# Attention stage of a graph kernel: VectorE's weighing split six and two around the scans, node matrix and pad fill moved

**Profiler page.** The page is one execution under the profiler, slowest core; times in us unless marked ns, Lnnn a source line. Parts: engine busy times, 40 slices in busy tenths (PEclk is TensorE's granted clock), DMA queues, the critical chain, the costliest instruction groups (busy, mean ns, idle before and its releaser), DMA issues. The chain is left out here.

```text
span 2899.5 us, 39432 instructions
## 1 busy us (share of the span) xinstructions
PE 2394.8 (83%) x9168; PEld 1178.6 (41%) x9246; DVE 2492.5 (86%) x3377; ACT 2061.6 (71%) x5972; POOL 1826.8 (63%) x1772
## 2 busy tenths in 40 slices
PE   4487888888888888888888857999999479999991
PEld 3243443333333333333443454444444234444440
DVE  6598999899999999989999876888888558888884
ACT  3587888888888888888888644666666156666661
POOL 7777777777777777771111044777775367777743
PEclk7699999999999999999999956999999679999995
DMA  1233233333333333332222134434332033333320
GB/s 38 78 95 97 86 95 101 95 97 98 101 94 101 91 88 100 99 92 74 66 67 66 50 110 109 105 101 101 104 99 86 25 97 94 94 89 91 93 77 20
DMA packets 171077, 250.95 MB, mean 87 GB/s; under 512 B 48039, under 2 KB 119808, under 8 KB 170690
## 3 DMA queue, kind: packets, MB, share of 16 engines
q1 hardware_dynamic: 108376, 194.96, 20.5%
q0 software_dynamic: 62560, 54.61, 10.0%
HBM read 166.04 MB, written 83.27 MB: 86 GB/s over the span
## 5 line engine op out<-in xcount | busy, mean ns | idle before, releaser
L761 POOL DMA_INDIRECT record<-in_x,edge_in x757 | 849.5, 1122 | 230.7 <-issue 229.2
L1706 POOL DMA_INDIRECT got<-projected,message_at x720 | 694.8, 965 | 284.0 <-issue 218.5
L923 PE MATMUL banks<-pair,same_node 128*128 128x512 f32 x1722 | 815.6, 602 | 0.0
L828 ACT ACTIVATE pair<-banks,runs 128x32 f32<-128x32 f32 x3936 | 724.6, 336 | 70.3 <-PE banks L935 70.3
L1739 PE MATMUL banks<-hot,x_parts 128*128 128x512 bf16 x2730 | 644.8, 380 | 34.7 <-ACT hot L1773 29.9
L1011 DVE TENSOR_TENSOR pair<-banks,runs 128x1536 f32<-128x1536 f32 x246 | 430.2, 1749 | 9.8 <-PE banks L944 9.6
L1739 PEld LDWEIGHTS banks<-hot,x_parts 128*128 128x128 bf16 x2808 | 276.5, 102 | 381.0 <-issue 124.0
L923 PEld LDWEIGHTS banks<-pair,same_node 128*128 128x128 f32 x1722 | 322.8, 193 | 254.7 <-issue 244.1
L1769 ACT ACTIVATE distance<-layer_facts,minus_line 128x1024 bf16<-128x1024 f16 x312 | 341.0, 1140 | 26.6 <-DMA layer_facts<-fact_table 23.4
L1839 DVE SCALAR_TENSOR_TENSOR typed<-layer_facts,group_no,banks 128x512 f32<-128x512 uint8 x312 | 233.2, 747 | 135.3 <-PE banks L1747 127.8
L776 POOL DMA_INDIRECT runs<-records,facts x123 | 132.6, 1078 | 310.6 <-DVE pair L1011 281.0
(11 more groups left out here) (349 smaller groups left out, 2876.8 us busy)
## 6 DMA issues: line engine op xcount, KB each, us to landing
layer_facts<-fact_table SPq DMA_DIRECT2D x156, 512.0 KB, 3.7
row_sums<-stored SPq DMA_DIRECT2D x123, 256.0 KB, 2.0
records<-record SPq DMA_DIRECT2D x32, 816.0 KB, 4.4
row_facts_at<-row_table SPq DMA_DIRECT2D x123, 128.0 KB, 3.0
row_peaks<-run_rows SPq DMA_DIRECT2D x123, 128.0 KB, 2.8
record<-in_x,edge_in POOLq DMA_INDIRECT x806, 2.4
got<-projected,message_at POOLq DMA_INDIRECT x720, 2.5
edge_in<-in_edges SPq DMA_DIRECT2D x32, 216.0 KB, 4.2
```

Of the source, the lines that this page charges most:

```text
L761: pool.indirect_dma_start(m.record[t][:, c, X_AT:X_AT + FEATS], None, d.x, bass.IndirectOffsetOnAxis(m.edge_in[t][:, c, FEATS:FEATS + 1], ...
L828: last = a.activation(pair[u1][:, s, f, :, :].rearrange("p c o -> p (c o)"), made[:, (f - low) * 2 * FEATS:(f - low + 1) * 2 * FEATS], ACT ...
L923: last = t.matmul(sums_ps[:, :], same_first[v][:, :] if s == 0 else same[v][:, :], pair[v][:, s, :, :, :].rearrange("p i c o -> p (i c o)" ...
L1706: pool.indirect_dma_start(got[i][:, s, :], None, m.projected[k], bass.IndirectOffsetOnAxis(m.message_at[:, n, s:s + 1], 0)).then_inc(got_i ...
```

**Timings so far.**

| what | value |
|---|---|
| time, median of 3 | 2892.02 us (2891.93 to 2894.01) |
| profiled execution | 2901.21 us, span 2899.5 us |
| busy: TensorE, VectorE, ScalarE, GpSimd | 83%, 86%, 71%, 63% of the span |
| L761, feature gathers | 757, 849.5 us, mean 1122 ns |
| L1000, weighing, 4 slots | 246, 296.6 us, mean 1206 ns |
| L776, record gathers | 123, 132.6 us, mean 1078 ns |

**Computes.**

```python
def _L0_gnn_ref(feat, efeat, W_msg, b_msg, W_attn, b_attn, src, dst):
    w_m = (efeat @ W_msg + b_msg).reshape(E, in_f, -1)     # E x 16 x 16
    w_a = (efeat @ W_attn + b_attn).reshape(E, in_f, -1)
    h_src = feat[src][:, :, None]
    e1 = w_m * h_src
    e2 = w_a * h_src
    seg_max = jax.ops.segment_max(e2, dst, num_segments=N)
    ex = jnp.exp(e2 - seg_max[dst])
    denom = jax.ops.segment_sum(ex, dst, num_segments=N)
    attn = ex / denom[dst]
    ft = jax.ops.segment_sum(e1 * attn, dst, num_segments=N)
    return ft.sum(axis=1)
```

**Modification.** The first weighing takes slots 0 to 5 and the second slots 6 and 7; both wait for both halves of the exponential, and TensorE waits for the second weighing ahead of slot 6 instead of slot 4. The node matrix moves from ahead of the pad fill to behind the scans. The pad fill moves from behind the three levels of the maximum to behind the first.

```diff
+        FIRST_WEIGHED = 6
...
-                            if s == SLOTS // 2:
+                            if s == FIRST_WEIGHED:
                                 pe.wait_ge(weighed, 2 * o + 2)
...
-                        half = slice(h * (SLOTS // 2), (h + 1) * (SLOTS // 2))
-                        dve.wait_ge(raised, 2 * o1 + h + 1)
+                        half = slice(0, FIRST_WEIGHED) if h == 0 else slice(FIRST_WEIGHED, SLOTS)
+                        dve.wait_ge(raised, 2 * o1 + 2)
                         v.tensor_tensor(pair[v1][:, half, :, 1, :], pair[v1][:, half, :, 1, :], pair[v1][:, half, :, 0, :], ALU.mult).then_inc(weighed, 1)
...
                         v.tensor_tensor(higher[:, 0:4, :, :], pair[u][:, 0:4, :, 0, :], pair[u][:, 4:8, :, 0, :], ALU.max).then_inc(halved, 1)
-                        dve.wait_ge(halved, 2 * n + 1)
-                        v.tensor_tensor(higher[:, 4:6, :, :], higher[:, 0:2, :, :], higher[:, 2:4, :, :], ALU.max).then_inc(halved, 1)
-                        dve.wait_ge(halved, 2 * n + 2)
-                        v.tensor_tensor(row_peak[u][:, :].rearrange("p (i o) -> p i o", o=FEATS), higher[:, 4, :, :], higher[:, 5, :, :], ALU.max).then_inc(row_peaked, 1)
-                        dve.wait_ge(facts_in[u], 16 * q + 16)
-                        at_least(dve, summed, n - 2)
-                        v.tensor_tensor(same[u][:, :], row_facts[u][:, 1, :], m.own_end[:, bass.ds(n, 1)].broadcast_to([128, 128]), ALU.is_equal).then_inc(nodes_marked, 1)
                     if is_block(n2):
...
                         v.copy_predicated(runs[u2][:, 1:SLOTS, :], free[u2][:, :].unsqueeze(2).broadcast_to([128, SLOTS - 1, RECORD]),
                                           runs[u2][:, 0:1, :].broadcast_to([128, SLOTS - 1, RECORD])).then_inc(picked, 1)
+                    if is_block(n):
+                        dve.wait_ge(halved, 2 * n + 1)
+                        v.tensor_tensor(higher[:, 4:6, :, :], higher[:, 0:2, :, :], higher[:, 2:4, :, :], ALU.max).then_inc(halved, 1)
+                        dve.wait_ge(halved, 2 * n + 2)
+                        v.tensor_tensor(row_peak[u][:, :].rearrange("p (i o) -> p i o", o=FEATS), higher[:, 4, :, :], higher[:, 5, :, :], ALU.max).then_inc(row_peaked, 1)
...
                         for h in range(2):
                             v.tensor_tensor_scan(m.peak[u][:, h, 1:129], row_facts[u][:, 0, :], peak_t_ps[:, h, :],
                                                  before[:, h, 128:129], ALU.add, ALU.max).then_inc(peak_run, 1)
+                    if is_block(n):
+                        dve.wait_ge(facts_in[u], 16 * q + 16)
+                        at_least(dve, summed, n - 2)
+                        v.tensor_tensor(same[u][:, :], row_facts[u][:, 1, :], m.own_end[:, bass.ds(n, 1)].broadcast_to([128, 128]), ALU.is_equal).then_inc(nodes_marked, 1)
                     weigh(1)
```

More of the change, by code:

```diff
@@ L666, in attention @@
         second_x_in, second_out, fourth_edges_in = sem("second_x_in"), sem("second_out"), sem("fourth_edges_in")
-        NV, NA, EARLY, BEFORE_HOLD, THREE = len(VEC_SLOTS), len(ACT_PARTS), 3, 1, 3
+        NV, NA, EARLY, BEFORE_HOLD, THREE, FIRST_WEIGHED = len(VEC_SLOTS), len(ACT_PARTS), 3, 1, 3, 6
         def shifted_by(q, u, by):
```

**Estimate beforehand.** GpSimd's feature gathers were taken to bound the first three quarters of attention, with GpSimd waiting for VectorE only in the last 27 or so blocks. 2892 + 69 - 7 = 2954 us, range 2875 to 2985.

**After the run.** The edit cost 1.8% of the run time.

The changed kernel took 2946.07 us (2943.52 to 2952.75, four runs) against 2891.97 us before: a ratio of 1.0184, 95% interval 1.0163 to 1.0205. It is 54 us slower. The profiled executions took 2901.21 us before, 9 us above its own median, and 2944.08 us after, so the two traces differ by only 42.9 us of span.

The account below looks back on a forecast made before the run.

Parts of the forecast that it names:

- GpSimd sets the pace through three quarters of attention: First three quarters of the attention stage: GpSimd's feature gathers run back to back, averaging 1.12 us, and never wait for VectorE.
- A gather that begins during such an operation stands until its end and needs 0.8 us more: During VectorE operations reading both operands from SBUF: a gather waits for the end, then needs some 0.8 us more.
- the six-slot weighing, being longer than the 1.24 us between gathers, loses the time by itself: First weighing: six slots take about 1.8 us, longer than the 1.24 us gather spacing, so every block holds one gather.
- the 0.5 us that was to be the least: Six-slot weighing: the one gather held in every block was to be held at least 0.5 us and up to 1.6 us.
- the freed gather then meets the two-slot weighing: Behind the scans: the successor of the gather freed from the six-slot weighing meets the two-slot weighing.
- 0.75 us on 92 blocks or 69 us: Blocks with feature gathers: 0.75 us more delay on each of some 92 blocks, 69 us lost.
- The step from 1.5 to 2.2 us a block: Gather delays per block, followed from the landing of the rows: some 2.2 us, against 1.5 us before the change.
- 7 us back in the last blocks: Last 27 or so blocks, feature gathers over: 0.25 us less for each between scans and subtraction, 7 us gained.
- The wait ahead of the scans, taken as mostly fixed: Last blocks: the scans' wait, 8.6 us in all, was to remain mostly TensorE's own.
- the strongest case for a faster kernel: All 120 blocks: gathers avoid the long weighing, and a shorter path saves 0.2 us each, 2868 us; faster had chance 0.22.

**Why the prediction was right in size and sign, and wrong about which part does it.**

The main cause of the slower time is that VectorE's operations with two SBUF operands hold GpSimd's gathers longer than before, in a stage where GpSimd sets the pace: the 757 feature gathers took 910.8 us instead of 849.5, and the last one began 54.5 us later, at 1349.7 instead of 1295.2 us. It is shown by the kernel in which nothing but the six-slot instruction was cut into two of three slots, with the order as changed: its feature gathers took 764.6 us, and the kernel 2865.8 us in place of 2946.1. With all eight slots in one instruction they took 937.7 us, and the kernel 2980.9 us. Both parts of the change share in it: the two moved operations with the old split of four and four slots already cost 37 us (2929.8 us), as 117 gathers lost 83.6 us to the weighings between 360 and 1200 us, where before 88 lost 55.0, and the six-slot instruction on top of them the other 16.

- **GpSimd sets the pace through three quarters of attention: right.** Between 100 and 1220 us after the change its only idle time is 0.30 us of issue ahead of each gather, while VectorE waits 88.8 us for gathered rows (to 1250 us), three times the 29.9 us of before. That growing wait at the pad fill is the effect and not the cause: with the instruction cut in two and the pad fill at the very same place it was 4.9 us (to 1220 us).
- **A gather that begins during such an operation stands until its end and needs 0.8 us more: right.** A weighing from 826.68 to 828.43 us let the gather begun at 827.04 end at 829.26; 0.83 us behind 828.43. Between 360 and 1200 us of the changed kernel this has no exception: all 207 gathers that began inside such a `tensor_tensor` (from 0.05 us behind its start to 0.14 us ahead of its end) ended 0.81 to 0.83 us behind its end, while all 252 that began inside the multiplication by the source features or the subtraction, which have one operand in PSUM, took 0.94 or 0.95 us. The Trainium skill, "SBUF — State Buffer", section "Who interferes with whom", says that a VectorE instruction with two SBUF inputs contends with a GpSimd instruction that reads SBUF. The traces agree, for gathers that read their offsets there: 2.22 us instead of 0.94 in this case.
- **That the six-slot weighing, being longer than the 1.24 us between gathers, loses the time by itself: wrong, and this is the step that failed.** The six-and-two split alone, in the kernel before, took 2890.5 us, ratio 0.9991. Its long weighing does hold one gather a block, as forecast, but mostly late: 48 of 66 gathers lost less than the 0.5 us that was to be the least (0.62 us on average). The shorter second weighing then holds its gathers for 0.1 us on average, and the sum over all operations stays: 1.50 us a block against 1.51. In the changed kernel the same weighing held 62 gathers in 63 blocks for 1.10 us on average, since there they begin earlier in it (by median 0.35 us behind its start, against 1.20). I had followed the gathers with all three moves in place and put the loss down to one of them. Moved alone, the pad fill cost 38 us (2931.2) and the node matrix 25 us (2918.3); both together with four and four slots cost 37 us (2929.8); all three 54. The parts do not add up; each changes when VectorE's operations begin against the gathers, and so which gathers they catch.
- **That the freed gather then meets the two-slot weighing: right for the changed kernel, not for the split.** Between 360 and 1200 us of the changed kernel, 55 gathers in 63 blocks lost 17.8 us to the two-slot weighing; with the split alone it was 7.4 us in 66 blocks, and only 16 gathers lost over 0.1 us. The forecast needed the other moves for it and did not say so.
- **The size of the loss, 0.75 us on 92 blocks or 69 us: somewhat too large.** The step from 1.5 to 2.2 us a block is 0.70 and not 0.75, which on 92 blocks makes 64 us, and 2949 us in all. The held time went from 1.51 to 2.12 us a block, 0.61 us, or 56 us on 92 blocks; the gathers of both kinds took 56.1 us more in all (61.3 more for the features, 5.2 less for the records).
- **7 us back in the last blocks: right, slightly small.** With no feature gathers left, a block takes 11.89 us instead of 12.22; 0.33 us on 27 blocks is 9 us. The wait ahead of the scans, taken as mostly fixed, shrank too, from 8.6 to 3.1 us. The gain comes from the split: the split alone gives 11.86 us, the pad fill alone 12.22, the node matrix alone 12.42. So the pad fill behind the first level saves VectorE nothing there, which the strongest case for a faster kernel had counted on.
- **That 2946 lies only 8 us from 2954 is in part luck.** In the traces the last feature gather begins 54.5 us later, where 69 us of loss was forecast, and 12.2 us are gained behind it, where 7 us was forecast; so the traces differ by 42.9 us and not by 62. The medians differ by 54 us because the profiled execution of the kernel before was 9 us above its own median, and that of the changed kernel 2 us below. In which stage the 9 us lie is not shown. What also stays open is which of the moved operations fixes the phase between the two engines in each order; no run was made that shifts the gathers instead of VectorE's work.

**What to carry to other kernels.**

Where GpSimd's gathers set the pace, count for each VectorE instruction with two SBUF operands how many gathers begin during it and what they lose; the busy shares don't show it, and an instruction moved without a change in its length can cost as much as a longer one. Cut such an instruction into shorter pieces before moving it: here two pieces of 0.95 us for one of 1.75 turned 1.0184 into 0.9904. How short they must be is not shown here: weighings of 1.20 us, also below the 1.24 us between undisturbed gathers, still left 1.0119 with the same moves. A reordering that makes VectorE's own path shorter (12.22 to 11.89 us a block) is worth that only in the part of the stage where VectorE, and not GpSimd, is what the others wait for.

**What the runs showed of the hardware that was not expected.**

- Between two adjacent VectorE instructions a standing gather gets through: with pieces of three slots touching at 812.0 us, the gather begun at 811.40 ended at 812.82 us, as if only the first had been there, although VectorE didn't pause (1.82 us for both pieces against 1.75 us for one of six slots).
- VectorE pays nothing in return: the six-slot weighing took 1.75 us where a gather stood through 1.39 us of it (at 826.68 us of the changed kernel), and 1.751 us on average from 1350 to 1610 us, where the feature gathers are over. Nor does a gather already under way delay it: with the split alone, the weighing begun at 807.27 us, 0.29 us behind a gather's start, took 1.74 us.
- Three reorderings that cost 38, 25 and -3 us one by one cost 54 us together, and the first two cost 37 us together and not 63.
